# Residual graph layers on one core: y kept in its PSUM bank, the norms' shifts on GpSimd, a new order of the slots, and unread products on TensorE

## Chip, cores and metric

One core of a Trainium2 chip runs the kernel. The metric is the device time of one execution in microseconds; the median of several runs counts. The profile is of one execution of its own.

## What is computed

There are 32 graphs of 256 nodes with 256 features. Each goes through a hypergraph layer with a residual, a layer norm, a graph convolution with a residual, and another layer norm. Cut to what matters:

```python
# layer 0, H = (adj != 0), w = first row of adj
xw = x @ W1.T
m  = Be * (H.T @ xw);  h = Dn * (H @ m) + b1          # Be = 1/column counts, Dn = 1/(H @ w)
h  = layer_norm(relu(h), gamma, beta)
y  = Dn * (H @ (Be * (H.T @ (h @ W2.T)))) + b2 + x
x  = _layernorm(x + y)
# layer 1, A = max(H, I), dinv = deg ** -0.5
out = _layernorm(x + tanh(dinv * (A @ (dinv * (x @ W)))  + b))
```

## The kernel before

**Arithmetic.** All products run in fp32r with each operand split in a high and a low part (names ending in hi and lo), so a product of two split operands is three products. ScalarE makes the high part by a copy that rounds; GpSimd or VectorE makes the low part by subtracting it.

**Stages of one graph.** adj is loaded, ScalarE takes its sign (Hb), SyncE transposes it by DMA (the first three graphs are transposed on TensorE instead), and ScalarE writes HT with the counts. HB is HT scaled by Be, with an extra column for the weights w. On TensorE follow, in this order for a graph: S = HT by HB (8 matmuls of 258 columns, banks 2 and 3), U (12 of 256, bank 1), R1 and R0 (6 of 512 each, banks 1 and 0), eight transposes of z in two sets (V banks 7 and 0), W (24 of 256, bank 7), Y (12, bank 5), Z (8, bank 6) and A (12, bank 4). After R VectorE makes z = R x Dn + b1; ScalarE takes its relu (v, for the statistics) and vhi, VectorE vlo. After W come hw, hwhi, hwlo. After Y VectorE writes y = Y x Dn + xb into an SBUF tile (line 506), takes its statistics with bn_stats and bn_aggr (bn_y, ag_y), GpSimd makes rs_y by a power and rsd = rs_y x dinv (line 289), VectorE makes xd = (y - mean) x rsd (line 586), ScalarE xdhi, GpSimd xdlo, which Z reads. ScalarE makes x1, the normalised y, with scale rs_y and shift nb_y (line 347). After A come a_pre, the tanh, res = x1 + tanh on GpSimd (line 327), its statistics, and out_t (line 413). The shifts nb_y and nb_o, minus mean times rstd, are made by ScalarE one column at a time (lines 450 and 392).

**Order.** The work is a software pipeline written out by hand. run_slots calls slot(t) on every engine for t from -5 on; in slot t each stage works on a graph at its own distance from t (live(t, 3) is graph t + 3). Each engine has its own in-order list of steps in slot, and between engines only semaphores order the work. Slots 5 and later run in a loop unrolled four times; those before and the last ones are written out, and so their steps can be left out or added with at(t, n). On TensorE the order in a slot is Y(t), Z(t-1), U(t+2), W(t+1), R1(t+2), R0(t+2), A(t-1), S(t+3), and the transposes of z(t+2), which wait for the second z (line 613, wait at line 788). SyncE's list has the loads, the DMA transposes (lines 237 and 238) and the output store (line 242), all on one queue. Buffers have 2 or 4 copies, by g % 2 or g % 4; PSUM tiles have one.

Of the kernel before, what the change touches and what calls it, by code (L numbers as in the profile page):

```python
# [21 lines left out]
def bass_resnorm_graph_layers(nc, x, adj, W1, b1, gamma, beta, W2, b2, W, b, out):  # L22
# [42 lines left out]
    with ctx:  # L65
# [3 lines left out]
        def sem(name):  # L69
# [49 lines left out]
        y = sb("y", [P, 2, CT, D])  # L119
# [40 lines left out]
        a_v1, a_nby, a_nbo, a_w, a_xd = (  # L160
            sem(n) for n in ("v_hi1", "y_shift", "o_shift", "hw_hi", "xd_hi"))
        a_x1, a_z, a_th, a_o, a_cg = (
            sem(n) for n in ("x1_ready", "z_hi", "tanh_done", "out_ready", "cnt_guarded"))
        a_nmy, a_nmo = (
            sem(n) for n in ("y_mean_negated", "o_mean_negated"))
# [36 lines left out]
        def _(sp):  # L202
# [9 lines left out]
            def slot(t, k):  # L212
                if at(t, -5):
                    sp.dma_start(gamma_b, row(gamma, DH)).then_inc(s_gb, 16)
                    sp.dma_start(beta_b, row(beta, DH)).then_inc(s_gb, 16)
                if at(t, -5):
                    sp.dma_start(W2n[:], W2.rearrange("(t p) d -> p t d", p=P)).then_inc(s_w2, 16)
# [3 lines left out]
                if at(t, -3):  # L221
# [17 lines left out]
                if live(t, -4):  # L239
                    g, j2 = t - 4, k % 2  # L240
                    sp.wait_ge(a_o, g + 1)
                    sp.dma_start(out[g].rearrange("(t p) c -> p t c", p=P), out_t[:, j2]).then_inc(s_out[j2], 16)
                if live(t, 5):
                    g, j = t + 5, (k + 1) % 4
                    sp.dma_start(adj_t[:, j], adj[g].rearrange("(t p) c -> p t c", p=P)).then_inc(s_adj[j], 16)
                if at(t, -4):
                    sp.dma_start(W1n[:], W1.rearrange("(t p) d -> p t d", p=P)).then_inc(s_w1, 16)
# [6 lines left out]
        def _(pool):  # L254
# [13 lines left out]
            def slot(t, k):  # L268
                if live(t, 1):
                    g, j2 = t + 1, (k + 1) % 2  # L270
                    pool.wait_ge(v_agv, g + 1)
                    nc.gpsimd.tensor_tensor(rs_v[:, j2], ag_v[:, j2, :, 1], half_pow[:], ALU.pow).then_inc(g_rsv, 1)  # L272
                if live(t, 2):
                    g, j, j2 = t + 2, (k + 2) % 4, k % 2
                    pool.wait_ge(v_sc, g + 1)
                    nc.gpsimd.tensor_tensor(dinv[:, j], sc_in[:, j2, 2:4], half_pow[:], ALU.pow).then_inc(g_dinv, 1)  # L276
                if live(t, 3):
                    g, j, j2 = t + 3, (k + 3) % 4, (k + 1) % 2
                    pool.wait_ge(g_wh, g + 1)
                    nc.gpsimd.tensor_tensor(HBlo[:, j2, :, C], wd_t[:, j, 0], HBhi[:, j2, :, C].bitcast(F32),  # L280
                                            ALU.subtract).then_inc(g_wl, 1)
                if live(t, 0):
                    g, j2 = t, k % 2
                    pool.wait_ge(v_agy, g + 1)
                    nc.gpsimd.tensor_tensor(rs_y[:, j2], ag_y[:, j2, :, 1], half_pow[:], ALU.pow).then_inc(g_rsy, 1)  # L285
# [4 lines left out]
                if live(t, 3):  # L290
                    g, j2 = t + 3, (k + 1) % 2
                    pool.wait_ge(a_bh, g + 1)
                    nc.gpsimd.tensor_tensor(Belo[:, j2], icnt[:, j2], Behi[:, j2].bitcast(F32), ALU.subtract).then_inc(g_bl, 1)
                if live(t, 3):
# [3 lines left out]
                                            Belo[:, j2].unsqueeze(2).to_broadcast([P, CT, C]), ALU.mult).then_inc(g_hb, 1)  # L298
                if live(t, 1):
# [3 lines left out]
                if live(t, 0):  # L303
                    g, j2 = t, k % 2
                    pool.wait_ge(a_xd, g + 1)
                    nc.gpsimd.tensor_tensor(xdlo[:, j2], xd[:, j2], xdhi[:, j2].bitcast(F32), ALU.subtract).then_inc(g_xd, 1)  # L306
                if live(t, 3):
                    g, j, j2 = t + 3, (k + 3) % 4, (k + 1) % 2
                    pool.wait_ge(a_x, g + 1)
                    nc.gpsimd.tensor_tensor(xlo[:, j2], x_t[:, j], xhi[:, j2].bitcast(F32), ALU.subtract).then_inc(g_x, 1)  # L310
                if at(t, -1):
# [4 lines left out]
                if live(t, -2):  # L316
# [510 lines left out]
```

## Time and profile before

| | us |
|---|---|
| median of 3 runs | 459.65 (459.33 to 461.15) |
| the profiled execution, by the clock of the runs | 461.18 |
| its span, first to last instruction | 459.4 |
| busy: TensorE, VectorE, ScalarE, GpSimd | 424.0, 391.9, 367.5, 349.3 |

The engines are PE (TensorE; PEld is its loading of weights, which overlaps the matmuls), DVE (VectorE), ACT (ScalarE), POOL (GpSimd) and SP (SyncE, which only issues transfers). A row names the line of the kernel, the engine, the operation and the tiles. All matmuls are issued by the helper product at line 662, so they are told apart by their tiles: Shi and xhi is U, W1hi and uhi is R, Ghi and vhi is W, hwhi and Shi is Y, HT and xdhi is Z, Whi and zhi is A, HBhi and HT is S. Matmul ends are modelled and overlap the next start, so starts are the better measure.

### The profile page before, as it was taken

What the parts mean: (1) busy time and instruction counts of PE and PEld (TensorE: products, weight loads), DVE (VectorE), ACT (ScalarE), POOL (GpSimd) and SP (SyncE); (2) the same over time, 40 slices, a digit from 0 to 9 for tenths busy, and PEclk for the clock granted to TensorE, in tenths of its full rate; (3) what the DMA queues carried; (4) which work ended last, traced back from release to release, by engine and by line L of the source; (5) the groups of instructions that cost most, each with busy time, mean ns of one, the idle gap of its engine ahead of it and who ended that gap; (6) DMA issues with size and microseconds to landing.
All of it is one profiled execution on the core that took longest, in us unless ns stands there. A gap on an engine that the chain in (4) does not pass through costs nothing.

```text
span 459.4 us, 9723 instructions
## 1 busy us (share of the span) xinstructions
PE 424.0 (92%) x3104; PEld 397.9 (87%) x3104; DVE 391.9 (85%) x1078; ACT 367.5 (80%) x965; POOL 349.3 (76%) x462
## 2 busy tenths in 40 slices
PE   0899999999999999999999999999999999999952
PEld 0789999999999999999999999999999999999841
DVE  3378889999999999999999999999999999999961
ACT  2666877888888888888898888888988888887784
POOL 2458767898777878977778789777777887777662
PEclk9999999999999999999999999999999999999996
DMA  8702112232222323321223333212233332110011
GB/s 235 143 7 65 53 53 59 58 81 65 55 57 70 80 80 80 80 63 44 59 73 80 80 80 80 57 42 67 74 80 80 82 82 64 40 61 23 25 46 68
DMA packets 62168, 31.84 MB, mean 69 GB/s; under 512 B 35776, under 2 KB 61504, under 8 KB 62144
## 3 DMA queue, kind: packets, MB, share of 16 engines
q1 hardware_dynamic: 62144, 31.54, 26.0%
q8 instruction: 12, 0.20, 0.2%
q14 instruction: 12, 0.10, 0.1%
HBM read 19.33 MB, written 8.39 MB: 60 GB/s over the span
## 4 chain that ended last, share of the span: by engine, by line
POOL 50%; PE 18%; issue 17%; DVE 8%; ACT 4%; DMA 1%; POOLq 0%; SPq 0%; ACTq 0%; DVEq 0%
PE ps L662 15%; POOL res L327 6%; POOL hwlo L302 6%; POOL xb L315 6%; POOL HBlo L297 5%; POOL xdlo L306 4%; POOL rs_y L285 4%; POOL rs_v L272 4%; POOL dinv L276 4%; POOL xlo L310 4%; POOL rs_o L319 3%; DVE xd L586 2%; PE ps L791 1%; DMA z<-in_L_gnn_W_dram 1%; POOL rsd L289 1%
## 5 line engine op out<-in xcount | busy, mean ns | idle before, releaser
L327 POOL TENSOR_TENSOR res<-x,a_pre 128x512 f32<-128x512 f32 x32 | 41.4, 1292 | 68.1 <-ACT a_pre L442 68.1
L586 DVE TENSOR_SCALAR xd<-y,ag_y,rsd 128x256 f32<-128x256 f32 x64 | 44.0, 730 | 9.2 <-POOL rsd L289 9.2
L302 POOL TENSOR_TENSOR hwlo<-hw,hwhi 128x512 fp32r<-128x512 f32 x32 | 42.8, 1338 | 3.8 <-ACT hwhi L364 3.8
L368 ACT CAST xdhi<-xd 128x512 fp32r<-128x512 f32 x32 | 19.9, 621 | 30.9 <-DVE xd L586 30.8
L306 POOL TENSOR_TENSOR xdlo<-xd,xdhi 128x512 fp32r<-128x512 f32 x32 | 41.4, 1293 | 1.5 <-ACT xdhi L368 1.5
L310 POOL TENSOR_TENSOR xlo<-x_t,xhi 128x512 fp32r<-128x512 f32 x32 | 41.4, 1293 | 1.0 <-ACT xhi L372 1.0
L315 POOL TENSOR_TENSOR xb<-x_t,b_b 128x512 f32<-128x512 f32 x32 | 41.8, 1306 | 0.0
L662 PE MATMUL ps<-W1hi,uhi 128*128 128x512 f32 x128 | 40.4, 397 | 0.5 <-DVE ulo L544 0.5
L662 PE MATMUL ps<-Ghi,vlo 128*128 128x256 f32 x256 | 40.8, 282 | 0.0
L662 PE MATMUL ps<-Glo,vhi 128*128 128x256 f32 x256 | 40.8, 282 | 0.0
L662 PE MATMUL ps<-Ghi,vhi 128*128 128x256 f32 x256 | 40.5, 280 | 0.0
L662 PE MATMUL ps<-W1lo,uhi 128*128 128x512 f32 x128 | 40.3, 396 | 0.0
L662 PE MATMUL ps<-W1hi,ulo 128*128 128x512 f32 x128 | 40.3, 396 | 0.0
L297 POOL TENSOR_TENSOR HBlo<-HT,Belo 128x512 fp32r<-128x512 f32 x32 | 35.5, 1110 | 2.5
L413 ACT ACTIVATE out_t<-res,nb_o,rs_o 128x256 f32<-128x256 f32 x64 | 34.9, 600 | 0.5
L347 ACT ACTIVATE x<-y,nb_y,rs_y 128x256 f32<-128x256 f32 x64 | 35.2, 601 | 0.0
L662 PEld LDWEIGHTS ps<-Glo,vhi 128*128 128x128 f32 x256 | 34.9, 188 | 0.0
L662 PEld LDWEIGHTS ps<-Ghi,vlo 128*128 128x128 f32 x256 | 34.8, 188 | 0.0
L662 PEld LDWEIGHTS ps<-Ghi,vhi 128*128 128x128 f32 x256 | 34.7, 189 | 0.0
L544 DVE TENSOR_TENSOR ulo<-ps,uhi 128x512 fp32r<-128x512 f32 x32 | 22.1, 692 | 14.1 <-ACT uhi L455 13.6
L386 ACT CAST Shi<-ps 128x512 fp32r<-128x512 f32 x32 | 18.8, 586 | 18.7 <-PE ps L662 18.7
L426 ACT ACTIVATE HT<-HTb 128x256 fp32r<-128x256 bf16 x58 | 23.7, 410 | 12.1 <-PE ps L662 12.1
(130 smaller groups left out, 1545.9 us busy)
## 6 DMA issues: line engine op xcount, KB each, us to landing
adj_t<-in_adj_dram SPq DMA_DIRECT2D x32, 256.0 KB, 2.9
x_t<-in_x_dram SPq DMA_DIRECT2D x32, 256.0 KB, 3.2
out_dram<-out_t SPq DMA_DIRECT2D x32, 256.0 KB, 2.2
z<-in_L_gnn_W_dram SPq DMA_DIRECT2D x2, 512.0 KB, 6.5
wd_t<-in_adj_dram SPq DMA_DIRECT2D x64, 1.0 KB, 2.7
HTb<-Hb SPq DMA_TRANSPOSE x58, 2.4
b_b<-in_L_gnn_b_dram SPq DMA_DIRECT2D x2, 256.0 KB, 7.1
x<-in_L_gnn_gamma_dram SPq DMA_DIRECT2D x1, 256.0 KB, 3.5
```

Of the source, the lines that this page charges most:

```text
L297: nc.gpsimd.tensor_tensor(HBlo[:, j2, :, 0:C], HT[:, j].bitcast(F32), Belo[:, j2].unsqueeze(2).to_broadcast([P, CT, C]), ALU.mult).then_in ...
L302: nc.gpsimd.tensor_tensor(hwlo[:, j2], hw[:, j2], hwhi[:, j2].bitcast(F32), ALU.subtract).then_inc(g_w, 1)
L306: nc.gpsimd.tensor_tensor(xdlo[:, j2], xd[:, j2], xdhi[:, j2].bitcast(F32), ALU.subtract).then_inc(g_xd, 1)
L310: nc.gpsimd.tensor_tensor(xlo[:, j2], x_t[:, j], xhi[:, j2].bitcast(F32), ALU.subtract).then_inc(g_x, 1)
L315: nc.gpsimd.tensor_tensor(xb[:, j2], x_t[:, j], b2h_b[:], ALU.add).then_inc(g_xb, 1)
L327: nc.gpsimd.tensor_tensor(res[:, j2], x1[:, j], th[:, j2], ALU.add).then_inc(g_res, 1)
L347: last = nc.scalar.activation(x1[:, j, c], y[:, j2, c], ACT.Identity, bias=nb_y[:, j2, c:c + 1], scale=rs_y[:, j2, c:c + 1])
L413: last = nc.scalar.activation(out_t[:, j2, c], res[:, j2, c], ACT.Identity, bias=nb_o[:, j2, c:c + 1], scale=rs_o[:, j2, c:c + 1])
L426: last = nc.scalar.activation(HT[:, j, e], source, ACT.Abs, accum_out=cnt[:, j2, e:e + 1])
L544: nc.vector.tensor_tensor(ulo[:, j2].rearrange("p t c -> p (t c)"), ps[:, U_BANK], uhi[:, j2].rearrange("p t c -> p (t c)").bitcast(F32), ...
L586: last = nc.vector.tensor_scalar(xd[:, j2, c], y[:, j2, c], ag_y[:, j2, c, 0:1], rsd[:, j2, c:c + 1], ALU.subtract, ALU.mult)
L662: last = nc.tensor.matmul(out_ap, left(q), right(q), start=(n == 0), stop=(n == total - 1))
```

## The change

- y is no longer a tile in SBUF: VectorE writes the sum back into bank 5, and bn_stats, xd and x1 read it there. TensorE's Y of the next graph therefore waits for x1 (a_x1) of this one.
- The shifts nb_y and nb_o are made on GpSimd, one multiplication of two columns each, in place of two one-column activations each on ScalarE.
- The order of every engine's slot is new, and so are several distances: S is made for graph t+2, the transposes for t+1, A for t-2; y is summed at the end of VectorE's slot for t+1; ScalarE makes HBhi and xhi for t+4 and Hb for t+5; the output is stored for t-6. R0 now comes before R1. The pipeline starts at slot -6, and slots up to 6 are written out ahead of the loop.
- SyncE waits for the last reader of a load's buffer (g_xb, v_sc, a_h). ScalarE's wait for p_z ahead of HT is left out; its copy of Z (zhi) stands ahead of HT.
- keep_busy(n) issues n matmuls of 128 columns into bank 1 that nothing reads: 60 and 16 in slot -6, and 22 or 25 at a time ahead of the last A, Y and Z.

```diff
-FIRST = -5
-AHEAD, BEHIND = 5, 4
-PEELED = 5
+FIRST = -6
+AHEAD, BEHIND = 6, 6
+PEELED = 7
...
-        y = sb("y", [P, 2, CT, D])
...
                 if live(t, 3):
                     g, j = t + 3, (k + 3) % 4
+                    if live(g, -4):
+                        sp.wait_ge(g_xb, g - 3)
                     sp.dma_start(x_t[:, j], x[g].rearrange("(t p) c -> p t c", p=P)).then_inc(s_x[j], 16)
...
+                if live(t, -6):
+                    g, j2 = t - 6, k % 2
+                    sp.wait_ge(a_o, g + 1)
+                    sp.dma_start(out[g].rearrange("(t p) c -> p t c", p=P), out_t[:, j2]).then_inc(s_out[j2], 16)
...
                 if live(t, 4):
                     g, j = t + 4, k
+                    if live(g, -4):
+                        sp.wait_ge(v_sc, g - 3)
...
+                if live(t, 6):
+                    g, j = t + 6, (k + 2) % 4
+                    if live(g, -4):
+                        sp.wait_ge(a_h, g - 3)
                     sp.dma_start(adj_t[:, j], adj[g].rearrange("(t p) c -> p t c", p=P)).then_inc(s_adj[j], 16)
...
+                if live(t, 0):
+                    g, j2 = t, k % 2
+                    pool.wait_ge(a_nmy, g + 1)
+                    nc.gpsimd.tensor_tensor(nb_y[:, j2], nm_y[:, j2], rs_y[:, j2], ALU.mult).then_inc(g_nby, 1)
...
+                if live(t, -3):
+                    g, j2 = t - 3, (k + 1) % 2
+                    pool.wait_ge(a_nmo, g + 1)
+                    pool.wait_ge(g_rso, g + 1)
+                    nc.gpsimd.tensor_tensor(nb_o[:, j2], nm_o[:, j2], rs_o[:, j2], ALU.mult).then_inc(g_nbo, 1)
...
+                if live(t, 0):
+                    g, j, j2 = t, k, k % 2
+                    act.wait_ge(g_nby, g + 1)
+                    for c in range(CT):
+                        last = nc.scalar.activation(x1[:, j, c], ps[:, Y_BANK, c * D:(c + 1) * D], ACT.Identity, bias=nb_y[:, j2, c:c + 1],
+                                                    scale=rs_y[:, j2, c:c + 1])
+                    last.then_inc(a_x1, 1)
...
-                    if live(g, -4):
-                        act.wait_ge(p_z, g - 3)
...
+                if live(t, 4):
+                    g, j2 = t + 4, k % 2
+                    act.wait_ge(v_bi, g + 1)
+                    nc.scalar.copy(Behi[:, j2], icnt[:, j2]).then_inc(a_bh, 1)
...
+                    for c in range(CT):
+                        last = nc.vector.bn_stats(bn_y[:, j2, c, 0:6], ps[:, Y_BANK, c * D:(c + 1) * D])
+                    last.then_inc(v_bny, 1)
...
+                    for c in range(CT):
+                        last = nc.vector.tensor_scalar(xd[:, j2, c], ps[:, Y_BANK, c * D:(c + 1) * D], ag_y[:, j2, c, 0:1], rsd[:, j2, c:c + 1],
+                                                       ALU.subtract, ALU.mult)
+                    last.then_inc(v_xd, 1)
...
+                if live(t, 1):
+                    g, j, j2 = t + 1, (k + 1) % 4, (k + 1) % 2
+                    dve.wait_ge(p_y, g + 1)
+                    for c in range(CT):
+                        last = nc.vector.scalar_tensor_tensor(ps[:, Y_BANK, c * D:(c + 1) * D], ps[:, Y_BANK, c * D:(c + 1) * D], Dn[:, j, c:c + 1], xb[:, j2, c], ALU.mult, ALU.add)
+                    last.then_inc(v_y, 1)
...
+            def keep_busy(n):
+
+                for _ in range(n):
+                    nc.tensor.matmul(ps[:, U_BANK, 0:P], ident_bf[:], ident_bf[:], start=True, stop=True)
...
+                if at(t, -6):
                     pe.wait_ge(s_id, 7)
+                    keep_busy(60)
                     pe.wait_ge(a_h, 1)
...
                 if live(t, 0):
                     g, j, j2 = t, k, k % 2
+                    if live(g, -1):
+                        pe.wait_ge(a_x1, g)
+                    if at(g, NG - 1):
+                        pe.wait_ge(v_u, NG)
+                        keep_busy(25)
                     pe.wait_ge(g_w, g + 1)
```

The new lists of one slot, by graph: TensorE S(t+2), A(t-2), V(t+1), Y(t), Z(t-1), U(t+2), W(t+1), R0(t+2), R1(t+2). VectorE bn_y(t), bn_v second half(t+1), ag_y(t), idn(t+2), ag_v(t+1), the diagonal(t+1), ulo(t+2), zlo(t-1), Dn(t+2), icnt(t+3), hw(t+1), xd(t), bn_o(t-2), z0(t+2), z1(t+2), ag_o(t-2), bn_v first half(t+2), a_pre(t-1), Slo(t+3), vlo(t+2) twice, the scalars(t+3), y(t+1). ScalarE xdhi(t), x1(t), v0(t+2), Shi(t+3), vhi(t+2) twice, out_t(t-3), v1(t+2), tanh(t-1), zhi(t), HT(t+4), cntg(t+4), uhi(t+3), nm_y(t+1), Behi(t+4), Hb(t+5), HBhi(t+4), nm_o(t-2), hwhi(t+2), xhi(t+4). GpSimd Belo(t+3), rsd(t), nb_y(t), HBlo(t+3), nb_o(t-3), hwlo(t+1), xdlo(t), rs_o(t-2), xlo(t+3), HBhi's last column(t+4), dinv(t+2), xb(t+2), res(t-1), rs_v(t+2), rs_y(t+1), HBlo's last column(t+4).

## Rows read from the trace of the kernel before

**Rows 1.** The page: busy time of each engine, and the granted clock by slice.

```profile
PE 424.0 (92%) x3104; PEld 397.9 (87%) x3104; DVE 391.9 (85%) x1078; ACT 367.5 (80%) x965; POOL 349.3 (76%) x462
...
PEclk9999999999999999999999999999999999999996
```

**Rows 2.** The waits: who waited for whom, total us, times, longest.

```profile
POOL res L327 <- ACT a_pre L442: 68.1, 31, 3.6
...
PEld ps L791 <- DVE z L613: 12.4, 28, 0.5
```

**Rows 3.** TensorE's timeline, one loop slot: start us, us, instruction, count.

```profile
217.70 0.41 PE L662 MATMUL ps<-HBlo,HT 128*128 128x258 f32 x2
218.34 0.66 PE L791 MATMUL ps<-ident,z 128*128 128x128 f32 x4 [0.23 <-DVE z L613]
...
219.19 0.48 PE L662 MATMUL ps<-hwhi,Shi 128*128 128x256 f32 x2
219.50 0.40 PE L662 MATMUL ps<-hwlo,Shi 128*128 128x256 f32 x2
219.74 0.40 PE L662 MATMUL ps<-hwhi,Slo 128*128 128x256 f32 x2
...
220.70 0.40 PE L662 MATMUL ps<-HT,xdhi 128*128 128x256 f32 x2
```

**Rows 4.** TensorE's timeline, two transposes of z in early slots.

```profile
47.49 0.66 PE L791 MATMUL ps<-ident,z 128*128 128x128 f32 x4 [0.22 <-DVE z L613]
...
60.29 0.60 PE L791 MATMUL ps<-ident,z 128*128 128x128 f32 x4
```

**Rows 5.** Busy time by engine in a loop slot: PE, PEld, DVE, ACT, POOL.

```profile
197.63:210.80 13.17, 12.94 (x98) 12.18 (x98) 11.98 (x34) 11.27 (x31) 10.76 (x15) 1.00 0.26 70
```

**Rows 6.** Groups of instructions by line: shapes, count, busy us, mean ns, idle before.

```profile
L586 DVE TENSOR_SCALAR xd<-y,ag_y,rsd 128x256 f32<-128x256 f32 x64 | 44.0, 730 | 9.2 <-POOL rsd L289 9.2
...
L347 ACT ACTIVATE x<-y,nb_y,rs_y 128x256 f32<-128x256 f32 x64 | 35.2, 601 | 0.0
...
L506 DVE SCALAR_TENSOR_TENSOR y<-ps,Dn,xb 128x256 f32<-128x256 f32 x64 | 27.5, 472 | 1.4 <-PE ps L662 1.4
...
L533 DVE BATCH_NORM_STATS2 bn_y<-y 128x6 f32<-128x256 f32 x64 | 22.8, 397 | 0.0
...
L285 POOL TENSOR_TENSOR rs_y<-ag_y,half_pow 128x2 f32<-128x2 f32 x32 | 22.3, 696 | 0.9 <-DVE ag_y L553 0.7
L544 DVE TENSOR_TENSOR ulo<-ps,uhi 128x512 fp32r<-128x512 f32 x32 | 22.1, 692 | 14.1 <-ACT uhi L455 13.6
...
L392 ACT ACTIVATE nb_o<-nm_o,rs_o 128x1 f32<-128x1 f32 x64 | 15.3, 289 | 0.8 <-POOL rs_o L319 0.6
...
L450 ACT ACTIVATE nb_y<-nm_y,rs_y 128x1 f32<-128x1 f32 x64 | 14.9, 280 | 0.0
...
L289 POOL TENSOR_TENSOR rsd<-rs_y,dinv 128x2 f32<-128x2 f32 x32 | 6.3, 197 | 2.5
```

**Rows 7.** VectorE's timeline in the tail, beside an idle GpSimd.

```profile
441.96 0.73 DVE L586 TENSOR_SCALAR xd<-y,ag_y,rsd 128x256 f32<-128x256 f32 x2 [0.53 <-POOL rsd L289]
```

**Rows 8.** TensorE's timeline in the head.

```profile
13.60 0.78 PE L662 MATMUL ps<-HBhi,HT 128*128 128x258 f32 x2
...
17.14 1.94 PE L784 MATMUL ps<-ident,z 128*128 128x128 f32 x8 [1.46 <-issue]
18.73 0.78 PE L662 MATMUL ps<-Shi,xhi 128*128 128x256 f32 x2
...
25.66 0.40 PE L662 MATMUL ps<-HBhi,HT 128*128 128x258 f32 x2
```

**Rows 9.** TensorE's timeline in the tail.

```profile
426.34 0.40 PE L662 MATMUL ps<-Whi,zhi 128*128 128x256 f32 x2
...
444.75 0.50 PE L662 MATMUL ps<-HT,xdhi 128*128 128x256 f32 x2 [1.56 <-POOL xdlo L306]
...
447.38 0.69 PE L662 MATMUL ps<-Whi,zhi 128*128 128x256 f32 x2 [1.43 <-DVE zlo L562]
```

More of the change, by code:

```diff
@@ L268, in slot @@
             def slot(t, k):
[L269 to L276, printed above, removed]
-                if live(t, 3):
[L278 to L285, printed above, removed]
+                if live(t, 3):
+                    g, j2 = t + 3, (k + 1) % 2
+                    pool.wait_ge(a_bh, g + 1)
+                    nc.gpsimd.tensor_tensor(Belo[:, j2], icnt[:, j2], Behi[:, j2].bitcast(F32), ALU.subtract).then_inc(g_bl, 1)
                 if live(t, 0):
@@ L519, in slot @@
                     last.then_inc(b_c, 1)
-                if live(t, 1):
-                    g, j2 = t + 1, (k + 1) % 2
-                    if at(g, 0):
-                        dve.wait_ge(s_bn, 7)
-                    if not live(t, 3):
-                        dve.wait_ge(v_bv0, g + 1)
-                    for c in range(CT):
-                        last = nc.vector.bn_aggr(ag_v[:, j2, c], bn_v[:, j2, c])
-                    last.then_inc(v_agv, 1)
                 if live(t, 0):
@@ new lines, in slot @@
+                if live(t, -2):
+                    g, j2 = t - 2, k % 2
+                    if at(g, NG - 2) or at(g, NG - 1):
+                        pe.wait_ge(v_u, NG)
+                        keep_busy(22)
+                    pe.wait_ge(v_z, g + 1)
+                    for c in range(CT):
+                        cs = slice(c * P, (c + 1) * P)
+                        last = product(ps[:, A_BANK, c * D:(c + 1) * D],
+                                       three(lambda q: zhi[:, j2, q, cs], lambda q: zlo[:, j2, q, cs],
+                                             lambda q: Whi[:, q], lambda q: Wlo[:, q]), DT)
+                    last.then_inc(p_a, 1)
@@ L695, in slot @@
                     last.then_inc(p_y, 1)
+                if at(t, -1):
+                    pe.wait_ge(s_id, 7)
+                    for o in range(DT):
+                        last = nc.tensor.matmul(ps[:, B_BANK, o * P:(o + 1) * P], b_sq[:, o], ident[:], start=True, stop=True)
+                    last.then_inc(b_ps, 1)
+                if at(t, -6):
+                    pe.wait_ge(a_h, 2)
+                    for e in range(CT):
+                        for c in range(CT):
+                            last = nc.tensor.transpose(psHT[1][:, e * C + c * P:e * C + (c + 1) * P],
+                                                       Hb[:, 1, c, e * P:(e + 1) * P], ident_bf[:])
+                    last.then_inc(p_ht, 1)
                 if live(t, -1):
                     g, j, j2 = t - 1, (k + 3) % 4, (k + 1) % 2
+                    if at(g, NG - 1):
+                        keep_busy(22)
                     pe.wait_ge(g_xd, g + 1)
@@ L714, in slot @@
                     last.then_inc(p_u, 1)
-                if at(t, -2):
-                    pe.wait_ge(s_id, 7)
-                    pe.wait_ge(w1_lo, 1)
-                    for o in range(DT):
-                        last = nc.tensor.matmul(ps[:, B_BANK, o * P:(o + 1) * P], b_sq[:, o], ident[:], start=True, stop=True)
-                    last.then_inc(b_ps, 1)
                 if at(t, -1):
@@ L746, in slot @@
                     pe.wait_ge(v_u, g + 1)
+                    product(ps[:, R_BANK[0], 0:DH],
+                            three(lambda q: uhi[:, j2, q, 0:P], lambda q: ulo[:, j2, q, 0:P],
+                                  lambda q: W1hi[:, q], lambda q: W1lo[:, q]), DT).then_inc(p_r0, 1)
+                if live(t, 2):
+                    g, j2 = t + 2, k % 2
                     product(ps[:, R_BANK[1], 0:DH],
```

451 lines of the change are left out of this document (205 added, 246 removed).

## The prediction

> **What bounds the kernel now.** I read the busy shares first. TensorE is busy 92% of the span at a clock that the profile grants at full rate nearly throughout, and VectorE, ScalarE and GpSimd follow at 85, 80 and 76% [rows 1]. Four engines are near full, so the waits decide which of them sets the pace. GpSimd's 68.1 us wait for the tanh is harmless, because nobody waits for GpSimd as long. TensorE's own side has one wait that comes in 28 slots: 12.4 us of weight loads that stood before the first transpose of z, released by VectorE's z (line 613) [rows 2].
>
> The timeline of one loop slot shows its size. The last pair of S starts at 217.70, two matmuls at 0.12 us each take it to 217.94, and the transposes start at 218.34: 0.40 us lost. The rest of the slot runs without a break: Y from 219.19, Z from 220.70, then U, W and R [rows 3]. In an early slot the same transposes did not wait, and from one set to the next there are 60.29 - 47.49 = 12.80 us [rows 4]. The loop slot is 13.17 us [rows 5]. So TensorE's work is about 12.8 us a graph, and one wait of 0.4 us is all that the loop loses. The head and the tail, up to the end of R(0) at 25.66 [rows 8] and from the end of the last R at 426.34 to 459.4 [rows 9], are 25.7 and 33.1 us; between them lie 400.7 us for 31 graphs, which is 389.5 plus 28 times 0.40.
>
> **The change, part by part.** (1) The order of all slots. On TensorE it becomes S(t+2), A(t-2), V(t+1), Y(t), Z(t-1), U(t+2), W(t+1), R0, R1(t+2). The transposes V wait for z1 of the R1 that ended the slot before, and S and A now lie between. At 0.12 us a matmul these are 20 matmuls, 2.4 us, against latencies and one z on VectorE, where before only S (and A, ahead of the second z) lay between. With the other positions laid out by hand, each input is ready with room: U has 3 us behind Slo, R0 about 1.1 us behind ulo, W about 2 us behind vlo, Y about 3 us behind hwlo, Z over 3 us behind xdlo. The tightest is R0. I take the 0.40 us as gone: 28 x 0.40 = **-11.2 us**. What is late next in a slot is then TensorE's own stream.
>
> (2) Do the others fit into 12.8 us? In the slot shown VectorE is busy 11.98, ScalarE 11.27 and GpSimd 10.76 us [rows 5]. The four one-column shifts leave ScalarE (2 x 289 and 2 x 280 ns) [rows 6], so it falls by 1.1 to 10.2; GpSimd gets two small multiplications of the kind of rsd, 197 ns each [rows 6], and rises to 11.2. So the covers have 2.6 and 1.6 us left, and VectorE at least 0.8.
>
> (3) y in its bank. The y sum, bn_y, xd and x1 keep their counts. Writing a PSUM bank in place of SBUF has no row; y itself already reads PSUM at 472 ns for 256 columns [rows 6]. I take no change, with plus or minus 0.1 us a pair as bounds. bn_y (397 ns) and x1 (601 ns) [rows 6] I leave as they are, same bounds. xd is the one that moves: 730 ns each, 1.46 a pair, beside a busy GpSimd, but 0.73 for the pair at 441.96, where GpSimd has stopped [rows 6, 7]. From PSUM it should cost what y costs, which is the nearest row: 0.94 a pair, so 0.5 us less in the loop and 0.2 more in the tail. That saving on VectorE is off the path: worth 0 in the loop, and its loss would only narrow VectorE's room from 1.3 to 0.8 us.
> The Trainium skill (VectorE: DVE Perf Modes, section Why PSUM operands drop a tier) speaks against this part: an fp32 operand in PSUM takes away VectorE's double rate, because both read ports can't be used there. By that rule, too, the last xd gets slower than its 0.73, and the sum ends 0.2 us higher than it would by the tail's row; for the loop it is no loss, since the row there shows no double rate to lose.
>
> (4) The new wait: TensorE's Y(t) waits for x1 of the graph before, since the bank is single. Z, U, W and both R stand behind it. The chain that must fit between the end of Y and the next Y is y 0.94, bn_y 0.79, rs_y 0.70, rsd and the shift 0.4, x1 1.20 [rows 6], some 4 us bare. With what the new orders put between (bn_v, Belo behind ScalarE's Behi, xdhi) I get 9 us. There are 12.8 - 1.5 = 11.3 us for it, so about 2 us of cover: cost 0. Beyond the cover each us costs a us a slot.
>
> (5) ScalarE's copy Behi now waits in the same slot for VectorE's icnt, which stands behind ulo and zlo (2 x 0.69 us, [rows 6]); ScalarE stands some 1.5 us there, with Hb, HBhi, hwhi and xhi behind it. 10.2 + 1.5 = 11.7, under 12.8: cost 0, cover 1.1 us. It is the narrowest ring of the new order.
>
> (6) The queues. SyncE's x load, both wd loads and the adj load get waits for the last reader of their buffer, which lies one to three slots back; the output store moves to two slots later, ahead of the wd loads and transposes. The transposes of the adjacency go out once Hb is made and have some 9 us before ScalarE reads them. The output buffer is stored about 12 us before it is written again. ScalarE's wait for Z ahead of HT falls away, as zhi now stands ahead of it. I count 0, and the cost, if a transfer were late, would be its lateness in each slot.
>
> (7) Unread products. 60 and 16 stand in the head, 25 and 22 at a time in the last slots, each where TensorE would wait. Of the head: W1's eight transposes start at 17.14 and U(0) at 18.73, 0.20 us each; in the loop eight start at 218.34 and Y at 219.19, 0.106 each [rows 3, 8]. The first pairs of S(0) and U(0) take 0.78 us against 0.40 [rows 3, 8]. The engine runs at half its full clock there, though the grant reads full. If the products lift it, the 8 + 8 + 12 matmuls of S(0), W1 and U(0) save 0.093 each: **-2.6 us**. The bounds are 0 (the clock falls again while it waits for Hb) and -3.5 (the other transposes too). In the tail the last A starts at 447.38 with pairs of 0.69 us instead of 0.40, and the Z before it with 0.50 [rows 9]: 12 x 0.1 = -1.2. The shift on GpSimd makes 2 x 289 ns into 0.2: -0.3. Against that the last Y waits some 0.4 for x1(30), behind xdhi on ScalarE, and xd costs 0.2. Tail: **-0.9**. The products themselves end before their wait does (25 of them about 1.4 us in a wait of 3), bound +0.5.
>
> (8) New borders between products. The first pair behind V takes longer: Y starts 0.31 us before its second pair, where 0.24 is usual [rows 3]. I allow 0.05 us a slot for borders that had none: **+1.4**, bounds 0 and +3.
>
> Sum: -11.2 - 2.6 - 0.9 + 1.4 = -13.3 us. The profiled execution took 461.18 us by the clock of the runs (span 459.4, 1.8 us around it); the median of the three is 459.65. 461.18 - 13.3 = 447.9 for a like execution, and **446.3** at the median.
>
> **The rivals.** (A) As summed: 446.3. (B) Half of the loop's wait stays, at R0 behind uhi and ulo, the narrowest place: 28 x 0.2 = +5.6, so 451.9. For it: ScalarE has nine pieces between vhi and uhi. Against: 1.1 us of room. (C) The clock is not held by the unread products: +2.6 + 1.2, so 450.1. For it: in the tail the clock was full again after waits of some 1.5 us and was not before A, so a gap too many undoes it. (D) No change: the ring of Behi and icnt holds ScalarE to about 13.2 us, 1.5 more than I laid out, and TensorE waits as before; only the tail is saved: 457.5 to 459.7. (E) Slower: the single Y bank. If the chain from Y to x1 takes L us, a slot costs L + 1.5. It decides from L = 11.3; at 11.7 the time is that of before; at 12.3 it is 31 us over the forecast, 477. For it: seven in-order waits on three engines lie in the chain. Against: x1 has 2 us of room and nothing behind y's write is long.
>
> **How the numbers follow.** A 0.50, B 0.20, C 0.13, D 0.09, E 0.08. A measurement of this kernel can tell about 0.5%, 2.3 us, from no change. Faster by more (under 457.3): A, B, C, 0.83; within: D, 0.09; slower: E, 0.08. The range goes from 442.5 (head at its best, no border cost) to 455 (B with no clock gained in the head, 454.5) and leaves out D and E.
>
> **What would show it.** Right: from one V to the next 12.8 us in the loop, no line of TensorE's with a wait in 28 slots; xd near 0.47 us; the first S, U and W1 at pairs of 0.40; the last A at 0.40 a pair. Wrong: TensorE waiting at Y for x1 (E), at R0 for ulo (B), ScalarE's Behi wait above 2.5 us a slot (D), pairs of 0.6 in the head (C).

## The result, and the profile after

The changed kernel takes **447.75 us** (446.80 to 448.44, four runs) against 459.62 us (459.33 to 461.15) for the kernel before on the same chip: a ratio of 0.9734, 95% interval 0.9704 to 0.9763. In a second set of runs the same kernel took 446.78 us, ratio 0.9723 (0.9699 to 0.9747). The forecast was 446.3 us with a range of 442.5 to 455.0. The profiled execution of the changed kernel took 446.80 us (span 444.8).

The page, busy time of each engine and the granted clock by slice, beside [rows 1]:

```profile
PE 425.3 (96%) x3271; PEld 405.3 (91%) x3271; DVE 382.9 (86%) x1078; ACT 337.6 (76%) x837; POOL 357.7 (80%) x526
...
PEclk9999999999999999999999999999999999999997
```

TensorE's busy time is as before, with 167 unread products in it; its share went from 92 to 96% because the span shrank. The waits, beside [rows 2]:

```profile
ACT Behi L433 <- DVE icnt L554: 48.8, 32, 1.9
...
DVE bn_v L609 <- ACT v L363: 13.3, 28, 1.1
```

No wait of TensorE's that comes in every slot is left; the line with 28 entries is gone. A wait of 1.5 us a slot at Behi has come, as laid out in (5). A loop slot of TensorE, beside [rows 3]:

```profile
222.46 0.60 PE L721 MATMUL ps<-ident,z 128*128 128x128 f32 x4
222.89 0.60 PE L728 MATMUL ps<-ident,z 128*128 128x128 f32 x4
223.25 0.48 PE L660 MATMUL ps<-hwhi,Shi 128*128 128x256 f32 x2
...
235.65 0.60 PE L728 MATMUL ps<-ident,z 128*128 128x128 f32 x4
```

From one second set of transposes to the next it is 235.65 - 222.89 = 12.76 us. Slots of 12.76 and 12.72 alternate, mean 12.74, where the slot was 13.17 [rows 5]. Busy time of PE, PEld, DVE, ACT and POOL in that slot, to be read beside [rows 5]:

```profile
223.27:236.03 12.76, 12.76 (x100) 12.22 (x97) 11.73 (x34) 10.32 (x27) 11.21 (x17) 1.00 0.27 74
```

ScalarE fell from 11.27 to 10.32 and GpSimd rose from 10.76 to 11.21, as summed in (2). The operations on y by the groups of instructions (busy us and mean ns of one, then the idle time before), beside [rows 6]:

```profile
L357 ACT ACTIVATE x<-ps,nb_y,rs_y 128x256 f32<-128x256 f32 x64 | 32.3, 553 | 0.0
L573 DVE TENSOR_SCALAR xd<-ps,ag_y,rsd 128x256 f32<-128x256 f32 x64 | 31.6, 534 | 0.5 <-POOL rsd L280 0.5
L648 DVE SCALAR_TENSOR_TENSOR ps<-ps,Dn,xb 128x256 f32<-128x256 f32 x64 | 28.0, 482 | 3.0 <-PE ps L660 3.0
L494 DVE BATCH_NORM_STATS2 bn_y<-ps 128x6 f32<-128x256 f32 x64 | 24.4, 423 | 1.1
```

xd fell from 730 to 534 ns, x1 from 601 to 553; y and bn_y rose by 10 and 26 ns. TensorE's head, beside [rows 8]:

```profile
12.93 0.48 PE L660 MATMUL ps<-HBhi,HT 128*128 128x258 f32 x2 [0.46 <-POOL HBlo L288]
...
15.60 1.06 PE L737 MATMUL ps<-ident,z 128*128 128x128 f32 x8 [1.46 <-issue]
...
22.53 0.41 PE L660 MATMUL ps<-HBhi,HT 128*128 128x258 f32 x2
```

and its tail, beside [rows 9]:

```profile
411.16 0.40 PE L660 MATMUL ps<-Whi,zhi 128*128 128x256 f32 x2
...
422.38 1.57 PE L671 MATMUL ps<-ident_bf 128*128 128x128 bf16 x25 [1.83 <-ACT x L357]
423.76 0.48 PE L660 MATMUL ps<-hwhi,Shi 128*128 128x256 f32 x2
...
434.21 0.50 PE L660 MATMUL ps<-Whi,zhi 128*128 128x256 f32 x2 [0.15 <-DVE zlo L544]
```

**Where the time went,** by the two spans: up to the end of R(0) 25.66 became 22.53 (-3.1); the 31 graphs from there to the last R 400.7 became 388.6 (-12.1); the tail 33.1 became 33.6 (+0.6). That is -14.6, while the medians differ by 11.9. The profiled execution of before lay 1.5 us above its median, in the upper of two groups into which its times fall (of 21 on one chip 14 lie from 459.1 to 459.9 us and 7 from 460.7 to 461.7), and that of after 1.0 below. So the parts are those of two executions, and their sum is not the gain of the medians.

### The profile page after: what moved, and what is told of

Its sections match the earlier page's. It is cut to its first block, busy times and chain, and to the rows that moved or that the text cites. A ratio compares the mean times of both kernels' runs of the same rounds, so it can differ in the third digit from the quotient of the medians.

```text
span 444.8 us, 9916 instructions
## 1 busy us (share of the span) xinstructions
PE 425.3 (96%) x3271; PEld 405.3 (91%) x3271; DVE 382.9 (86%) x1078; ACT 337.6 (76%) x837; POOL 357.7 (80%) x526
## 4 chain that ended last, share of the span: by engine, by line
PE 91%; DVE 3%; POOL 1%; DMA 1%; issue 1%; ACT 1%; SPq 0%; ACTq 0%; POOLq 0%; DVEq 0%
PE ps L660 84%; PE ps L721 3%; PE ps L728 3%; DMA x<-in_L_gnn_beta_dram 1%; DVE xd L573 0%; PE ps L671 0%; DVE bn_o L580 0%; POOL rs_o L306 0%; DVE a_pre L477 0%; POOL xdlo L302 0%; POOL res L329 0%; DVE out_t L482 0%; DVE W1lo L519 0%; PE ps L737 0%; POOL HBlo L288 0%
## 5 line engine op out<-in xcount | busy, mean ns | idle before, releaser
L329 POOL TENSOR_TENSOR res<-x,a_pre 128x512 f32<-128x512 f32 x32 | 41.4, 1294 | 12.1 <-ACT a_pre L393 12.1
L298 POOL TENSOR_TENSOR hwlo<-hw,hwhi 128x512 fp32r<-128x512 f32 x32 | 41.5, 1296 | 10.7 <-ACT hwhi L454 10.6
L333 POOL TENSOR_TENSOR rs_v<-ag_v,half_pow 128x2 f32<-128x2 f32 x32 | 24.9, 779 | 29.7 <-DVE ag_v L528 29.7
L433 ACT CAST Behi<-icnt 128x2 fp32r<-128x2 f32 x32 | 6.2, 192 | 48.8 <-DVE icnt L554 48.8
L563 DVE SCALAR_TENSOR_TENSOR hw<-ps,rs_v,bW_b 128x256 f32<-128x256 f32 x64 | 28.0, 480 | 9.9 <-PE ps L660 9.9
L371 ACT ACTIVATE vhi<-ps 128x512 fp32r<-128x512 f32 x32 | 19.1, 598 | 22.7 <-PE ps L721 22.7
L609 DVE BATCH_NORM_STATS2 bn_v<-v 128x6 f32<-128x512 f32 x32 | 22.2, 694 | 13.4 <-ACT v L363 13.3
L288 POOL TENSOR_TENSOR HBlo<-HT,Belo 128x512 fp32r<-128x512 f32 x32 | 33.3, 1041 | 0.2
L357 ACT ACTIVATE x<-ps,nb_y,rs_y 128x256 f32<-128x256 f32 x64 | 32.3, 553 | 0.0
```

The costliest lines, as they stand in the source:

```text
L288: nc.gpsimd.tensor_tensor(HBlo[:, j2, :, 0:C], HT[:, j].bitcast(F32), Belo[:, j2].unsqueeze(2).to_broadcast([P, CT, C]), ALU.mult).then_in ...
L298: nc.gpsimd.tensor_tensor(hwlo[:, j2], hw[:, j2], hwhi[:, j2].bitcast(F32), ALU.subtract).then_inc(g_w, 1)
L329: nc.gpsimd.tensor_tensor(res[:, j2], x1[:, j], th[:, j2], ALU.add).then_inc(g_res, 1)
L357: last = nc.scalar.activation(x1[:, j, c], ps[:, Y_BANK, c * D:(c + 1) * D], ACT.Identity, bias=nb_y[:, j2, c:c + 1], scale=rs_y[:, j2, c: ...
L563: last = nc.vector.scalar_tensor_tensor(hw[:, j2, c], ps[:, W_BANK, c * D:(c + 1) * D], rs_v[:, j2, c:c + 1], bW_b[:], ALU.mult, ALU.add)
L609: nc.vector.bn_stats(bn_v[:, j2, 0, 0:6], v[:, j2, 0]).then_inc(v_bv0, 1)
```

## The experiments

Each run's time is a median, and its ratio is to the kernel before on the same chip (459.62 to 459.84 us in all sets). Unless said otherwise it is compared with the changed kernel's second median, 446.78 us; its first was 447.75, so across sets a difference of under 1 us is not read.

**The unread products of the head.** The changed kernel without them:

```diff
-                    keep_busy(60)
...
-                    keep_busy(16)
```

> The changed kernel without the 60 and 16 unread products of the head. My theory: they lift TensorE's clock in the head, so without them W1's eight transposes take 0.2 us each again and the first S and U start with pairs of 0.6 to 0.8 us; the end of the first R moves from 22.5 back to about 25.3, and the time grows by 2.5 to 3 us (ratio to before 0.979). Rival: the earlier R comes from the new order of the loads and the slots, the clock adds nothing: less than 0.7 us.

Measured: 448.37 us, ratio 0.9748 (0.9725 to 0.9771), 1.6 us more than the changed kernel in its second set and 0.6 more than in its first. Its head:

```profile
13.47 0.78 PE L660 MATMUL ps<-HBhi,HT 128*128 128x258 f32 x2
...
17.00 1.94 PE L735 MATMUL ps<-ident,z 128*128 128x128 f32 x8 [1.46 <-issue]
...
25.23 0.40 PE L660 MATMUL ps<-HBhi,HT 128*128 128x258 f32 x2
```

The durations are those of [rows 8]: 0.78 and 1.94 us, against 0.48 and 1.06 with the products. The matmuls get faster as forecast, and by these two traces that is worth 25.23 - 22.53 = 2.7 us. The profile's granted clock reads 1.00 in the head of both, so the durations alone show it. By the medians it is 0.6 to 1.6 us, not the 2.5 to 3 expected, and the intervals of the two ratios overlap. The point at which the matmuls of the head get faster is not the same in each execution: here it fell inside U(0). In the trace of the kernel before with xd in another form (below), which has no unread products, the transposes of W1 took 1.06 us already, and the first R began 1.7 us earlier than in the profile of before (21.09 against 22.75).

**The unread products of the tail.** The changed kernel without those of the last slots (25, and 22 at a time):

```diff
-                        keep_busy(25)
...
-                        keep_busy(22)
```

> The changed kernel without the 25 and 22 at a time of the last slots. My theory: the last A goes back to half rate (+1.2 us), but the last Y starts 1.4 us earlier, since its 25 unread products stand behind the wait for x1 and so delay it; in sum within 0.5 us of the changed kernel. Rival (as predicted): they cost nothing and hold the clock, so without them +1.2 us or more.

Measured: 446.69 us, ratio 0.9704 (0.9683 to 0.9725): no difference that the runs can tell. The tail shows two effects that cancel:

```profile
422.77 0.50 PE L660 MATMUL ps<-hwhi,Shi 128*128 128x256 f32 x2 [1.83 <-ACT x L357]
...
423.73 0.63 PE L660 MATMUL ps<-hwhi,Shi 128*128 128x256 f32 x2
...
434.58 0.63 PE L660 MATMUL ps<-Wlo,zhi 128*128 128x256 f32 x2
```

Y(31) starts as soon as x1(30) is done, 1.4 us earlier in relation to its wait than with the products. But most of it, Z(30) behind it and the last A run at 0.63 us a pair. The granted clock of these stretches is 0.57 (423 to 427 us) and 0.50 (433.9 to 436), and 0.50 is the lower of its two levels (1.2 of 2.4 GHz). So the 25 products stood on the chain: the wait for x1 (line 742) is ahead of them, not behind.

**The wait behind the products.** One line moved:

```diff
-                    if live(g, -1):
-                        pe.wait_ge(a_x1, g)
                     if at(g, NG - 1):
                         pe.wait_ge(v_u, NG)
                         keep_busy(25)
+                    if live(g, -1):
+                        pe.wait_ge(a_x1, g)
```

> The changed kernel with the wait for x1 moved behind the 25 unread products of the last Y. My theory: in the changed kernel these products start only when x1 has come, so all of their 1.4 us lies on the last chain; with the wait behind them the last Y starts 1.3 to 1.4 us earlier, with its clock still full: 1.3 us faster than the changed kernel. Rival: hwlo or something else is late by then and nothing is gained (below 0.4 us).

Measured: 445.53 us, ratio 0.9683 (0.9664 to 0.9701), 1.25 less. The products now run inside the wait:

```profile
420.38 1.57 PE L671 MATMUL ps<-ident_bf 128*128 128x128 bf16 x25
422.37 0.50 PE L660 MATMUL ps<-hwhi,Shi 128*128 128x256 f32 x2 [0.42 <-ACT x L357]
```

**y back in SBUF,** the rest of the change kept; y, bn_y, xd and x1 use a buffer y, and TensorE doesn't wait for x1:

```diff
-... scalar_tensor_tensor(ps[:, Y_BANK, c * D:(c + 1) * D], ps[:, Y_BANK, c * D:(c + 1) * D], ...
+... scalar_tensor_tensor(y[:, j2, c], ps[:, Y_BANK, c * D:(c + 1) * D], ...
...
-                        pe.wait_ge(a_x1, g)
```

> The changed kernel with y in a tile of SBUF again: the sum is written there, bn_y, xd and x1 read it, and Y no longer waits for x1; order, shifts and unread products stay. My theory: in the new order VectorE has 0.7 us of idle time a slot, so xd at 1.46 a pair fits: the loop slot stays 12.72 us from transposes to transposes, and the last Y starts 1.5 us earlier: 1 to 2 us faster than the changed kernel (about 446.3 by median, ratio to before 0.971). Rival: the shorter xd is what frees the loop; then the 0.4 us wait returns in 28 slots and the time is 458 to 459.

Measured: 446.35 us, ratio 0.9699 (0.9678 to 0.9720), 0.4 to 1.4 us less than the changed kernel's two medians, so hardly to be told from it. The loop's slots are 12.72 and 12.76 as well. What the bank gives and takes lies at the ends. xd (duration of one: least/median/most):

```profile
L574 DVE TENSOR_SCALAR xd<-y,ag_y,rsd x64: 400/412/1528, 41.4 to 428.4; 128x256 f32<-128x256 f32 x64
```

In one early slot a pair of xd from SBUF takes 2.52 us, and TensorE waits for z behind it:

```profile
45.24 0.66 PE L722 MATMUL ps<-ident,z 128*128 128x128 f32 x4 [1.01 <-DVE z L596]
```

That costs 1.1 us (this slot is 11.59 us long, and 10.48 in the changed kernel). From the end of the last R to the end, in turn, it takes 31.5 us instead of 33.6. Y(31) starts 10.7 us behind that R here, 11.2 with the wait behind the products and 12.6 in the changed kernel. So most of the 2.1 us is the place of the 25 products, and about 0.5 is Y(31)'s wait for x1(30).

**Both combined:** only the last two graphs keep y in SBUF.

```diff
+    def in_sbuf(g):
+        return isinstance(g, int) and g >= NG - 2
...
-                    if live(g, -1):
+                    if live(g, -1) and not in_sbuf(g - 1):
                         pe.wait_ge(a_x1, g)
```

> The changed kernel, where the last two graphs alone keep y in SBUF (y in its bank for the other 30). My theory: y in the bank is worth about 1.3 us in an early slot (where GpSimd held xd for 2.5 us a pair) and costs 2.1 us in the tail, where Y waits for x1; this version has both gains: 2 us faster than the changed kernel and 0.7 to 1.2 us faster than y in SBUF throughout, about 445.3. Rival: the tail gains less, as xdlo of graph 30 now ends later; then within 0.5 us of y in SBUF throughout, 446.3.

Measured: **444.74 us**, ratio 0.9676 (0.9652 to 0.9700), 2.0 less than the changed kernel and the fastest median of all. The last Y has no wait for x1 here, so the 25 products no longer stand behind one. Moving that wait alone had given 1.25 of the 2.0, and the two intervals overlap (0.9652 to 0.9700 and 0.9664 to 0.9701), so what the last two graphs in SBUF add is not shown.

**The changed kernel again,** in the set of runs of the last three:

> The changed kernel itself, as the reference for the others of this set: 447 to 448 us by median. Nothing is changed in it, so every theory expects the same.

Measured: 446.78 us, ratio 0.9723 (0.9699 to 0.9747), 1.0 below its first set and 0.2 below what was expected.

**Is the old loop's wait VectorE's?** The kernel before with xd in the form with two tensor inputs, where one xd alone takes longer:

```diff
-                        last = nc.vector.tensor_scalar(xd[:, j2, c], y[:, j2, c], ag_y[:, j2, c, 0:1], rsd[:, j2, c:c + 1], ...
+                        last = nc.vector.scalar_tensor_tensor(xd[:, j2, c], y[:, j2, c], ag_y[:, j2, c, 0:1],
+                                                              rsd[:, j2, c:c + 1].to_broadcast([P, D]), ...
```

> The kernel before, where xd alone is issued in another form: the same arithmetic as an operation of two tensors (y and the broadcast rsd) with the mean as scalar. In the rows of before such forms take about 0.45 us for 256 columns beside a busy GpSimd, against 0.73 for the present one. Theory A: the order causes the wait before the transposes; then nothing changes, 459.6. Theory B: the wait is VectorE's lateness, hw, then xd, then z, bn_o, z, and 0.5 us less on xd takes most of the 0.4 us away: 448 to 451, slot near 12.8.

Measured: 465.1 us, ratio 1.0105 (1.0085 to 1.0125), 1% slower. Neither theory had expected that.

```profile
PEld ps L791 <- DVE z L613: 18.0, 29, 0.7
```

```profile
L586 DVE SCALAR_TENSOR_TENSOR xd<-y,ag_y,rsd x64: 472/487/1268, 42.7 to 446.5; 128x256 f32<-128x256 f32 x64
```

The pair took 1.67 us in the loop instead of 1.46, the slot 13.37 instead of 13.17, TensorE's wait 0.60 instead of 0.40. The premise that this form takes less time failed. But the 0.2 us of VectorE went one to one into the slot, which theory A excludes and B's mechanism asks for: in the old order TensorE's wait was VectorE's own lateness at the second z.

**One moved step in the old order.** The kernel before, with the statistics bn_o behind the second z in VectorE's list instead of between the two. The same edit puts bn_v's second half ahead of ag_o, where it stood behind it:

```diff
+                if live(t, 2):
+                    ...
+                    nc.vector.scalar_tensor_tensor(z[:, j2, 0], ps[:, R_BANK[0], 0:DH], Dn[:, j, 0:1], b1_b[:], ...
                 if live(t, -2):
                     g, j2 = t - 2, k % 2
                     dve.wait_ge(g_res, g + 1)
                     for c in range(CT):
                         last = nc.vector.bn_stats(bn_o[:, j2, c, 0:6], res[:, j2, c])
...
-                    nc.vector.scalar_tensor_tensor(z[:, j2, 0], ps[:, R_BANK[0], 0:DH], Dn[:, j, 0:1], b1_b[:], ...
```

> The kernel before with one step moved: VectorE's bn_o stands behind the second z instead of between the two. Theory now: the loop's wait of 0.40 us is VectorE's lateness at the second z, whatever causes it (xd held by GpSimd to 1.46 us, bn_o in between: 0.85 us from z to z); with bn_o away the second z ends 0.85 us earlier and the transposes start when S ends: the wait is gone in 28 slots, slot 12.78, time 448 to 449, nearly all that the new order brings. Rival: the ring through VectorE is full (busy 12 of 13.2 us with in-order waits), so the loss reappears at another product and the time falls by less than 3 us.

Measured: 447.85 us, ratio 0.9722 (0.9698 to 0.9747). The two z in the kernel before, then VectorE and TensorE in one loop slot of this run:

```profile
216.01 0.75 DVE L600 SCALAR_TENSOR_TENSOR z<-ps,Dn,b_b 128x512 f32<-128x512 f32 x1
...
217.53 0.75 DVE L613 SCALAR_TENSOR_TENSOR z<-ps,Dn,b_b 128x512 f32<-128x512 f32 x1
```

```profile
211.50 0.75 DVE L600 SCALAR_TENSOR_TENSOR z<-ps,Dn,b_b 128x512 f32<-128x512 f32 x1
212.17 0.74 DVE L605 SCALAR_TENSOR_TENSOR z<-ps,Dn,b_b 128x512 f32<-128x512 f32 x1
212.83 0.75 DVE L611 BATCH_NORM_STATS2 bn_o<-res 128x6 f32<-128x256 f32 x2
```

```profile
213.45 0.60 PE L791 MATMUL ps<-ident,z 128*128 128x128 f32 x4
...
226.19 0.60 PE L791 MATMUL ps<-ident,z 128*128 128x128 f32 x4
```

In the kernel before, the two z start 1.52 us apart (216.01 and 217.53), here 0.67. The transposes no longer wait and the slot is 226.19 - 213.45 = 12.74 us. So moving bn_o in the old order gives the whole gain of the loop, with y in SBUF and the shifts on ScalarE. The swap of bn_v and ag_o stands behind both z, so it can't have moved the transposes of its own slot; it was not run without the other.

**That step with the head's products:**

```diff
+                    keep_busy(60)
...
+                    keep_busy(16)
```

> The old order with the one moved step (statistics of the first half-norm behind the second z on VectorE), with the 60 and 16 unread products of the new head added before the first graph. The old kernel with the moved step ran 447.85. If the products raise the clock ahead of work that is on the path in this head as well, 1.0 to 2 us come off: 446.3 (445.8 to 447). If the gain of the head's products came only with the new head's order, it stays at 447.5 to 448.5.

Measured: 446.48 us, ratio 0.9695 (0.9672 to 0.9718), 1.4 less than without. The eight transposes of W1 took 1.06 us here and 1.94 without. The faster matmuls don't depend on the new order; of the time, the intervals of the two ratios overlap here too. This small version takes the same time as the whole change.

**The new order by itself.** y in SBUF, both shifts on ScalarE, no unread products:

```diff
+                    act.wait_ge(g_rsy, g + 1)
+                    act.wait_ge(a_nmy, g + 1)
+                    for c in range(CT):
+                        last = nc.scalar.activation(nb_y[:, j2, c:c + 1], nm_y[:, j2, c:c + 1], ACT.Copy, scale=rs_y[:, j2, c:c + 1])
+                    last.then_inc(g_nby, 1)
...
-                    nc.gpsimd.tensor_tensor(nb_y[:, j2], nm_y[:, j2], rs_y[:, j2], ALU.mult).then_inc(g_nby, 1)
```

> The new order by itself: y in SBUF, both shifts on ScalarE, no unread products anywhere. My theory says that the loop's gain is the order's alone: a slot of 12.74 us as in the changed kernel, no wait of TensorE in the loop. Against the changed kernel it loses the head's products (1.0 to 1.6 us by the medians so far) and what ScalarE's longer list costs at the two ends (0 to 1 us), and it gains the tail's wait for x1 (-1.3 to -2 us). Sum: 447.5, 446.5 to 449.5. The rival, that the shifts had to leave ScalarE for the new order to run without a wait (the ring Behi <- icnt had 1.1 us of cover by my sum and two shifts ask 0.8 of it), expects a wait of 0.1 to 0.5 us a slot, so 450 to 460.

**The changed kernel with only the shifts back on ScalarE** (the diff just shown, and the same for nb_o):

> The changed kernel with both shifts back on ScalarE, where they took 0.46 and 0.37 us a slot. ScalarE waited 0.67 to 0.83 us a slot for V's product in the changed kernel, and y -> x1 had 1.8 us left before the next Y. So my theory expects no wait in the loop, slots of 12.74, and 0 to +1 us at the two ends: 446.5 to 448.5. The rival (shifts are what freed ScalarE; the time left at its waits isn't the time left in its ring) expects that V's residual and x1 come late and that TensorE waits 0.1 us or more in a slot: 449.5 or more.

Measured: the order alone 460.18 us, ratio 0.9998 (0.9984 to 1.0011), **no gain at all**; the changed kernel with the shifts back 458.14 us, ratio 0.9954 (0.9936 to 0.9972), 11.4 us over the changed kernel. My theory fell in both, and the rival's statement holds. Waits of the order alone, then of the kernel with the shifts back:

```profile
PEld ps L666 <- DVE ulo L545: 10.9, 29, 1.6
```

```profile
ACT Behi L438 <- DVE icnt L559: 51.4, 32, 2.1
DVE bn_v L614 <- ACT v L361: 40.3, 30, 1.9
...
PEld ps L665 <- DVE ulo L544: 9.2, 28, 1.7
```

ScalarE waits for VectorE once a slot, VectorE for ScalarE once a slot, and TensorE has a wait at R0 behind ulo again. That is a closed ring: each of the two engines waits in its turn for what the other made. ScalarE's and VectorE's timelines of that kernel show its parts:

```profile
221.68 0.19 ACT L438 CAST Behi<-icnt 128x2 fp32r<-128x2 f32 x1 [1.79 <-DVE icnt L559]
...
224.76 0.47 ACT L349 ACTIVATE nb_y<-nm_y,rs_y 128x1 f32<-128x1 f32 x2
225.26 1.02 ACT L355 ACTIVATE x<-ps,nb_y,rs_y 128x256 f32<-128x256 f32 x2
226.18 0.63 ACT L361 ACTIVATE v<-z 128x512 f32<-128x512 f32 x1
...
234.71 0.19 ACT L438 CAST Behi<-icnt 128x2 fp32r<-128x2 f32 x1 [1.67 <-DVE icnt L559]
```

```profile
226.84 0.69 DVE L614 BATCH_NORM_STATS2 bn_v<-v 128x6 f32<-128x512 f32 x1 [1.38 <-ACT v L361]
...
234.53 0.15 DVE L559 RECIPROCAL icnt<-cntg 128x2 f32<-128x2 f32 x1
```

The ring goes from Behi through Hb, HBhi, nm_o, hwhi, xhi, xdhi, nb_y and x1 to v. Then come bn_v on VectorE and 7.7 us of its list without a gap down to icnt, and from there Behi again: 234.71 - 221.68 = 13.03 us, and 13.03 to 13.05 in 18 of the 22 distances between 103 and 392 us. Of the changed kernel, three of the same lines:

```profile
153.50 0.19 ACT L433 CAST Behi<-icnt 128x2 fp32r<-128x2 f32 x1 [1.57 <-DVE icnt L554]
...
166.64 0.19 ACT L433 CAST Behi<-icnt 128x2 fp32r<-128x2 f32 x1 [1.94 <-DVE icnt L554]
...
179.16 0.19 ACT L433 CAST Behi<-icnt 128x2 fp32r<-128x2 f32 x1 [1.70 <-DVE icnt L554]
```

Once something makes a slot late (13.14), the next takes 12.52, with no gap in the ring's parts. I read that as the ring's own length, against TensorE's 12.74, so its cover is **0.22 us**. nb_y adds 0.50 to ScalarE's part of the ring (from 224.76 to 225.26), and 12.52 + 0.50 = 13.02 agrees with the 13.03 to 13.05 measured. nb_o stands outside the ring, behind v; neither shift was moved by itself. With y in SBUF and the order alone the distances are 13.10, some 0.06 more: x1 took 1.10 instead of 1.02 us a pair there.

**The single bank of y.** x1 moved behind the second half of v's residual on ScalarE:

```diff
-                if live(t, 0):
-                    ...
-                        last = nc.scalar.activation(x1[:, j, c], ps[:, Y_BANK, c * D:(c + 1) * D], ACT.Identity, ...
...
+                if live(t, 0):
+                    ...
+                        last = nc.scalar.activation(x1[:, j, c], ps[:, Y_BANK, c * D:(c + 1) * D], ACT.Identity, ...
```

> The changed kernel with x1 behind the residual of the second half of v on ScalarE, so that the one bank of y comes free later. The chain Y -> x1 ended 1.8 us before the next Y in the changed kernel. The theory of my rival E (the single bank sets the slot once the chain from Y to the end of x1 is longer than 11.3 us) expects TensorE to stand before Y in every slot, and the slot to grow by as much as x1 moves beyond 1.8 us: 1 to 3 us a slot in 30 slots, so 475 to 540 us. If the bank's chain isn't closed as I said (other steps give way instead), the wait is under 0.3 us a slot and the time under 457.

Measured: 504.73 us, ratio 1.0964 (1.0928 to 1.1000).

```profile
209.14 0.50 PE L660 MATMUL ps<-hwhi,Shi 128*128 128x256 f32 x2 [1.65 <-ACT x L375]
...
223.76 0.50 PE L660 MATMUL ps<-hwhi,Shi 128*128 128x256 f32 x2 [1.65 <-ACT x L375]
```

```profile
221.71 0.60 ACT L364 ACTIVATE vhi<-ps 128x512 fp32r<-128x512 f32 x1 [1.27 <-PE ps L721]
```

The slot is 223.76 - 209.14 = 14.62 us, 1.88 longer than 12.74, in some 30 slots. In the changed kernel x1 ended 1.8 us before the next Y:

```profile
220.42 1.01 ACT L357 ACTIVATE x<-ps,nb_y,rs_y 128x256 f32<-128x256 f32 x2
```

So the wait for x1 can set the slot, as rival E has it. But it is not E's chain that closed here. x1 now stands behind vhi, which waits 1.27 us for the transposes V, and these stand just ahead of Y on TensorE. Beside V's start at 221.07 x1 ends at 223.70 here, and in the changed kernel at 221.43 beside 222.46. It moved by 3.7 us, the 1.8 of cover and 1.9 more. What happens when the operations on y themselves take longer was not run.

## Why the prediction held, and which of its steps did not

**The sum.** 446.3 us was forecast, 447.75 and 446.78 measured. Terms missed in opposite directions, and one reason was right only for the change as a whole. The low end of the range doesn't follow from what is named for it: the head at its best and no border cost give 446.3 - 0.9 - 1.4 = 444.0, not 442.5.

**(1) The order.** 28 x 0.40 = 11.2 us were to go; from the first R to the last 12.1 went. The wait is gone at V. "I take the 0.40 us as gone" is right of the change and wrong of the order: alone it gives 460.18 us, as before. It replaces the lateness of the second z by a ring of 13.10 us. In the old order the whole wait hung on bn_o between two z.

**(2), (5) The others fit, and Behi's ring.** The engine sums were right (10.32 and 11.21 us measured, 10.2 and 11.2 forecast), and so was the wait of 1.5 us at Behi. The step that failed is "cover 1.1 us": I took ScalarE's busy time plus its wait, 11.7, for the ring. The ring changes engine: through v it goes on over VectorE, and it is 12.52 us long. The time that the shifts leave to ScalarE looked like room to spare, and 0.50 us of it, nb_y, is what the loop's gain hangs on in this order. Rival D (the ring holds the loop, 457.5 to 459.7) is what two of the experiments are, at 458.14 and, just above its range, 460.18. I gave it 0.09 for a ring 1.5 us longer than laid out; it lay 0.22 us away. The prediction's own sum held a warning: with the shifts left on ScalarE it gives 11.27 + 1.5 = 12.8 us and no cover. The prediction gave the whole 11.2 us to the order instead.

**(3) y in its bank.** xd was to be 0.94 a pair and is 0.99. In the loop nothing came of it, as forecast, and y in SBUF gives the same time. x1 and bn_y, left as they were, moved by -48 and +26 ns, inside the bounds; of bn_y's 26 the bank makes 4, since it takes 419 ns with y in SBUF in the new order. The 1.46 of the old pair was misread as two slow operations (see the last section). In the tail the wait for x1 cost the 0.4 that had been forecast: Y(31) starts 10.8 us behind the last R in the kernel before and 11.2 with the wait behind the products.

**(4) The new wait.** Cost 0, cover 2: the cover measured 1.8, and when x1 was moved 3.7 us later the slot grew by 1.88.

**(6) The queues.** None of the loads, transposes and stores appears among the waits of the four computing engines in the loop; 0 stands.

**(7) Unread products.** Head -2.6: the durations fell as laid out, the traces say -2.7 and the medians -0.6 to -1.6, inside the bounds. The tail was to save 0.9 and cost 0.6. From the start of the last A to the end it became 1.4 us shorter (12.0 to 10.6), where 1.2 + 0.3 had been forecast. Up to it 2.0 were lost (21.04 to 23.05) instead of 0.4 + 0.2. The step that failed is "the products themselves end before their wait does": the code has the wait for x1 ahead of the 25, so that their 1.4 us follow it. Moving the wait gave 1.25 us back.

**(8) New borders.** +1.4 had been allowed; the slot is 12.74 where 12.80 had been read in an early slot, so the term is 0 or slightly negative. The two sets of transposes up to Y take 223.25 - 222.46 = 0.79 us where they took 0.85 behind their wait, and that is the 0.06 between 12.80 and 12.74.

So, by the spans, the loop with its borders was forecast at -9.8 and gave -12.1, the head gave 0.5 more than forecast and the tail 1.5 less: misses of opposite sign, most of which cancelled in the sum. That the number came out so near is in part luck.

**What stays open.** Which executions get the faster matmuls early in the head, and by what, isn't settled: the runs' medians show about half of what the traces show. The slots that come late by 0.12 to 0.4 us, at about the same graphs in the changed kernel and in its variants, were not traced to a cause. That this makes the 1.5 us between the two groups of times of the kernel before would fit the 1.7 us between the two traces of its head, and isn't shown. The shifts on GpSimd in the old order were not run.

## What to carry to other kernels

An engine's busy time plus its wait is no measure of how near a ring is: follow the waits across engines until they close, and read the ring's own length from a slot in which it catches up. A few small operations can be worth the whole gain if they lie in such a ring, and nothing if they lie outside. Before all slots are laid out anew, move the one step ahead of the late instruction: here it gave as much. And unread products belong ahead of the wait that they are to fill: behind it, the last 25 cost 1.25 us.

## What the runs showed of the hardware

xd from SBUF has two prices. In the kernel before, its median is 414 ns and its longest 1136, and 730 is the mean [rows 6]: in the loop one of each pair is held until GpSimd is done with HBlo. The instruction of GpSimd and the pair of xd:

```profile
214.58 1.12 POOL L297 TENSOR_TENSOR HBlo<-HT,Belo 128x512 fp32r<-128x512 f32 x1
```

```profile
214.38 1.46 DVE L586 TENSOR_SCALAR xd<-y,ag_y,rsd 128x256 f32<-128x256 f32 x2 [0.32 <-POOL rsd L289]
```

They end at 215.70 and 215.84. The form with two tensor inputs was held in the same way (median 487, longest 1268 ns). From PSUM all 64 took 531 to 545 ns, though in the loop they too ran beside HBlo: none was held. The Trainium skill (SBUF — State Buffer, section Who interferes with whom) has it that VectorE in a two-port mode, or with two inputs in SBUF against a GpSimd instruction that reads SBUF, contends with GpSimd for one shared pair of ports, and that whoever comes second is blocked for the whole instruction. The traces agree for both forms. So PSUM as the source costs 0.12 us an operation where GpSimd is idle. On the mean it is shorter where GpSimd is busy: 534 ns against 646 from SBUF in the new order, and against 730 in the old one, where PSUM was not run. What [rows 6] suggested, an xd that is slow each time, was a mean of the two.
